# Starting the experts on eight complete tiles from a table made after 12 of 14 groups, with the last nine row scatters behind that start

### What does this kernel compute?

```python
h = tokens(images, W) + b                                  # [64*196, 192]
def attn(x):                                               # 12 heads of each token, 2 x 8 numbers each
    q, k, v = split(x @ W_attn.T)
    y = (softmax(q1 k1') v - lam * softmax(q2 k2') v) * (1 - LAMBDA_INIT)
    return y @ W_out.T
h = h + attn(layernorm(h))
def ffn(x):                                                # E = 4 experts, 192 -> 768 -> 192
    expert = argmax(softmax(x @ gate_w + gate_b - gate_center))
    return gelu(x @ w1[expert] + b1[expert]) @ w2[expert] + b2[expert]
h = h + ffn(layernorm(h))
```

### What was edited?

The table of tiles is made in two parts. After 12 of the 14 groups are placed, VectorE lists eight tiles whose 384 rows are already complete; the other 28 entries are made while the first tiles run. The rows of tiles 0 and 1 are loaded as soon as the scatters of those 12 groups have landed. The step loop ends nine steps sooner; the nine scatters that it then leaves are issued by GpSimd behind the normalisation of tile 1 and ahead of the outputs of tile 0. The products of weights and values of the last two tiles move from GpSimd to VectorE, and the output projection of the last four tiles comes one step later in TensorE's order. The experts' code becomes a class whose stages are called from the engines' attention code; the ranking of the last group stands between tile 0's up- and down-projection. To fit in the memory, buffers share space, so all four experts' weights are loaded and split at step 4, and GpSimd's first product waits until they are stored.

```diff
+EARLY_GROUPS = 12
+EARLY = 8
+SEGMENTS = 2 * E
...
                 load_patches(sp, c, a, 0, 0)
-                for e in range(2):
-                    load_raw(sp, c, a, e, e)
+                for e in range(E):
+                    load_raw(sp, c, a, e)
                 load_patches(sp, c, a, 1, GTOK)
...
-    SPLIT_IN = {4: (0, 1), N // 128 + 7: (2, 3)}
+    SPLIT_IN = {4: range(E)}
...
+    BY_VECTOR = (N // 128 - 2, N // 128 - 1)
+    TAIL = N // 128 - 4
...
-        av_prod = [sb(f"av_prod{i}", [128, HEADS * D]) for i in range(2)]
+        av_prod = [c["area"][:, i * HEADS * D:(i + 1) * HEADS * D] for i in range(2)]
...
+        SCATTERED = N // 128 + H1_AT + 1 - SCATTER_AT
...
-            for t in range(N // 128 + SCATTER_AT):
+            for t in range(N // 128 + H1_AT + 1):
                 step(t // STEPS, t % STEPS)
...
         @block.sync
...
+            for e in range(E):
                 sp.wait_ge(w_low, e + 1)
+                sp.dma_start(dram["w1_part"][e], c["w1_split"][e]).then_inc(w_stored, 16)
...
-            sp.wait_ge(table_done, 3)
+            sp.wait_ge(w_stored, 16 * E)
+            sp.wait_ge(w2_stored, 48 * E)
+            sp.wait_ge(early_done, 2)
+            expert = expert_of(sp, c, 0)
+            load_part(sp, c, dram, 0, expert)
+            load_w2(sp, c, dram, 0, expert)
+
+
+            for u, done in enumerate(scattered):
+                sp.wait_ge(done, 16 * ((EARLY_GROUPS + 1 - u // GT) // 2))
+            for j in range(2):
+                ex.load_rows(sp, j, first_row_of(sp, c, j))
+            expert = expert_of(sp, c, 1)
+            load_part(sp, c, dram, 1, expert)
+            load_w2(sp, c, dram, 1, expert)
+            ex.load_tile(sp, 2, 0)
+
+            sp.wait_ge(fill_set, 1)
             for e in range(E):
                 row = sp.value_load(fill_i[0:1, e:e + 1], min_val=0, max_val=ALL_ROWS - TILE)
                 sp.dma_start(dram["rows"][bass.ds(row, TILE), :].rearrange("(p i) d -> p i d", p=128),
                              pad[:]).then_inc(padded, 16)
+            for j in range(3, EARLY):
+                ex.load_tile(sp, j, j % 2)
+
+
+            sp.wait_ge(table_done, 2)
+            for done in scattered:
+                sp.wait_ge(done, 16 * (GROUPS // 2))
             sp.wait_ge(padded, 16 * (SPARE + E))
+            with sp.Fori(EARLY // 2, TILES // 2) as i:
+                for u in range(2):
+                    ex.load_tile(sp, i * 2 + u, u)
...
         @block.tensor
...
-                    pe.wait_ge(av_done, t.tile + 1)
-                    wait(pe, yt_copied, t.tile)
+                    if t.tile in BY_VECTOR:
+                        pe.wait_ge(value_done, BY_VECTOR.index(t.tile) + 1)
+                    else:
+                        pe.wait_ge(av_done, t.tile + 1)
+                    wait(pe, yt_copied, t.tile if t.tile <= TAIL else t.tile - 1)
...
+                output(At(i, u, OUT_AT + 1), True)
...
             loop(pe, step)
+
+
+            ex.transposes(pe, 0, 0)
+            ex.up(pe, 0, 0)
+            rank(GROUPS - 1)
+            ex.transposes(pe, 1, 1)
+            pe.wait_ge(base_done, GROUPS)
+            pe.wait_ge(slot_done, GROUPS)
+            ex.down(pe, 0, 0)
+            ex.tensor(pe)
...
         @block.vector
...
+                if i * STEPS + u == N // 128 + SCORE_AT:
+                    early(1)
...
+                if i * STEPS + u == N // 128 + SCORE_AT - 1:
+                    early(0)
+                t = At(i, u, AV_AT)
+                if t.there and t.tile in BY_VECTOR:
...
+                    v = qv[t.slot][:, 1, :].rearrange("p (k d) -> p k d", k=HEADS)
+                    w = weight_v[:, t.two * HEADS:(t.two + 1) * HEADS].rearrange("p h k -> p k h").unsqueeze(3)
+                    for at, h0, h1 in ((0, 0, HA), (HEADS * DA, HA, HEADS)):
+                        shape = [128, HEADS, h1 - h0, DV]
+                        piece = values(t)[:, at:at + HEADS * (h1 - h0) * DV]
+                        last = nc.vector.tensor_tensor(
+                            piece.rearrange("p (k h d) -> p k h d", k=HEADS, h=h1 - h0),
+                            w[:, :, h0:h1].broadcast_to(shape), v.unsqueeze(2).broadcast_to(shape), ALU.mult)
+                    last.then_inc(value_done, 1)
...
             loop(dve, step)
...
+            ex.stats(dve, 0, 0)
+            ex.normal(dve, 0, 0)
+            ex.split(dve, 0, 0)
+            ex.stats(dve, 1, 1)
+            last = At(0, N // 128 - 1, 0)
+            for part in range(5):
+                choose(last, part)
+            ex.normal(dve, 1, 1)
+            for part in range(3):
+                put(last, part)
+            nc.vector.tensor_copy(fill_i[:], c["next_row"][0:1, :]).then_inc(fill_set, 1)
+            ex.split(dve, 1, 1)
+            ex.finish(dve, 0, 0)
+            for j in range(1, 4):
+                ex.stats(dve, j + 1, (j + 1) % 2)
+                ex.normal(dve, j + 1, (j + 1) % 2)
+                ex.split(dve, j + 1, (j + 1) % 2)
+                ex.finish(dve, j, j % 2)
+                table(j - 1)
+            ex.vector(dve)
 
         @block.gpsimd
         def _(pool):
...
-                if t.there:
+                if t.there and t.tile not in BY_VECTOR:
+                    if t.tile == 0:
+
+                        pool.wait_ge(w_stored, 16 * E)
                     if not t.two:
...
+                    scatter(t)
+                if i * STEPS + u == N // 128 + H1_AT:
+                    ex.normal_pool(pool, 0, 0)
                 t = At(i, u, GATE_AT)
...
             loop(pool, step)
 
-        return scattered
+
+            ex.normal_pool(pool, 1, 1)
+            late = {0: range(SCATTERED, N // 128)}
+            for j in range(4):
+                if j:
+                    ex.normal_pool(pool, j + 1, (j + 1) % 2)
+                for tile in late.get(j, ()):
+                    scatter(At(0, tile, 0))
+                ex.write(pool, j, j % 2)
+            ex.pool(pool)
...
+    def normal_pool(self, pool, j, u):
+        nc, passed = self.nc, self.passed
+        wait(pool, self.mv_done, SLOTS * (j + 1), passed)
+        wait(pool, self.xn_done, SLOTS * j, passed)
+        nc.gpsimd.tensor_scalar(self.veps[:], self.mv[:, :, 1], EPS, None, ALU.add).then_inc(self.eps_done, 1)
+        wait(pool, self.eps_done, j + 1, passed)
+        nc.gpsimd.tensor_tensor(self.rstd[:], self.veps[:], self.neg_half[:].broadcast_to([128, SLOTS]),
+                                ALU.pow).then_inc(self.rstd_done, 1)
+        pool.wait_ge(self.w2_loaded[u], self.round_of(j, u, 16))
+        if not (isinstance(j, int) and j < 2):
+            wait(pool, self.written[u], (j - u) * (8 * SLOTS), passed)
+        nc.gpsimd.tensor_tensor(self.h1b2[u], self.x_in[u][:, :, 0:D],
+                                self.b2[u].unsqueeze(1).broadcast_to([128, SLOTS, D]),
+                                ALU.add).then_inc(self.h1b2_done, 1)
+        nc.gpsimd.tensor_copy(self.token[u][:], self.x_in[u][:, :, KB + DG]).then_inc(self.token_done, 1)
```

More of the change, by code:

```diff
@@ L321, in attend @@
         number = sb("number_f", [128, GT])
-        w1_high = [sb(f"w1_high{i}", [128, 2, HID]) for i in range(2)]
         pad = sb("pad", [128, SLOTS, ROW])
@@ L329, in attend @@
         over = sb("over", [1, E, LEAST_TILES])
-        tiles_to = sb("tiles_to", [1, E])
         tiles_of = sb("tiles_of", [1, E])
         index = sb("index", [1, TILES])
[L333 to L338, removed]
+        until = sb("until", [1, SEGMENTS, SEGMENTS])
+        jump = sb("jump", [1, SEGMENTS])
+        to_expert = sb("to_expert", [1, SEGMENTS])
+        complete = sb("complete", [1, E, EARLY])
+        complete_rows = sb("complete_rows", [1, E, EARLY])
+        segment = sb("segment", [1, SEGMENTS])
+        begin = sb("begin", [1, SEGMENTS + 1])
+        upto = sb("upto", [1, SEGMENTS, SEGMENTS])
+        ends = sb("ends", [1, SEGMENTS])
+        moved = sb("moved", [1, SEGMENTS])
+        ended = sb("ended", [1, TILES - EARLY, SEGMENTS])
+        ended_t = sb("ended_t", [1, TILES - EARLY, SEGMENTS])
+        shifted = sb("shifted", [1, TILES - EARLY])
         expert_i, row_i, fill_i = c["expert_i"], c["row_i"], c["fill_i"]
@@ L490, in step @@
                     mm.then_inc(yt_done, 1)
+                output(At(i, u, OUT_AT + 1), True)
                 t = At(i, u, PLACE_AT)
                 if t.there and t.last:
[L494 to L504, removed]
+                    rank(t.group)
                 t = At(i, u, QKV_AT)
@@ L518, in step, with rank, output @@
                     mm.then_inc(qkv_done, 1)
-                t = At(i, u, OUT_AT)
-                if t.there:
[L521 to L527, removed]
-            loop(pe, step)
+                output(At(i, u, OUT_AT), False)
+            def rank(group):
+                pe.wait_ge(chosen_done, group + 1)
+                wait(pe, base_done, group)
+                flat = chosen_b[:].rearrange("p j e -> p (j e)")
```

(157 more changed lines are left out.)

431 lines of the change are left out of this document (182 added, 249 removed).

### What does the profiler show before the change?

How to read it: one execution, slowest core, us unless ns; L and a number is a source line. 1 busy time by engine, 2 the same in 40 slices (tenths; PEclk the granted TensorE clock), 3 DMA queues, 4 the chain that set the end, 5 groups by cost and what they waited for, 6 DMA issues and landing times.

```text
span 1238.8 us, 24056 instructions
## 1 busy us (share of the span) xinstructions
PE 1125.1 (91%) x7728; PEld 1097.4 (89%) x7728; DVE 902.0 (73%) x1261; ACT 632.1 (51%) x2007; POOL 874.1 (71%) x851
## 2 busy tenths in 40 slices
PE   4789999999999999999999964299999999999995
PEld 3689999999999999999999963299999999999995
DVE  2699999999999999999999994244444444444441
ACT  0557666666666666666666641133343343333431
POOL 1177899999999999999999998335444454454452
PEclk9999999999999999999999987599999999999998
DMA  9872022031120220202200003777777777777770
GB/s 267 248 149 90 5 103 103 17 104 50 67 106 15 107 103 15 106 26 91 105 16 14 14 17 132 244 236 240 236 243 261 257 241 256 259 242 251 256 244 4
DMA packets 72209, 171.64 MB, mean 139 GB/s; under 512 B 23774, under 2 KB 45610, under 8 KB 67520
## 3 DMA queue, kind: packets, MB, share of 16 engines
q1 hardware_dynamic: 62240, 151.07, 37.5%
q0 software_dynamic: 9888, 19.54, 4.5%
HBM read 142.64 MB, written 31.68 MB: 141 GB/s over the span
## 4 chain that ended last, share of the span: by engine, by line
POOL 52%; PE 36%; issue 4%; DVE 2%; DMA 1%; ACT 1%; POOLq 0%; SPq 0%; DVEq 0%; ACTq 0%
POOL at_av_prod L800 34%; PE experts_p_oe L1096 17%; PE experts_p_he L1083 15%; POOL rows L814 8%; POOL at_weight L791 3%; POOL at_rstd L773 3%; PE experts_p_te L1072 2%; POOL at_rstd_h L773 2%; PE at_p_h L468 1%; DVE at_qk_prod L627 1%; POOL at_veps L771 1%; POOL at_shift L784 1%; DVE at_score L656 1%; DMA rows<-at_rows,at_slot 1%; PE at_p_yT L487 0%
## 5 line engine op out<-in xcount | busy, mean ns | idle before, releaser
L800 POOL TENSOR_TENSOR at_av_prod<-at_weight,at_qv 128x1536 f32<-128x1536 f32 x196 | 442.1, 2277 | 3.9
L627 DVE TENSOR_TENSOR at_qk_prod<-at_qv,at_p_qkv 128x2304 f32<-128x2304 f32 x98 | 249.9, 2550 | 14.8 <-ACT at_qv L604 9.4
L656 DVE TENSOR_REDUCE at_score<-at_qk_prod 128x288 f32<-128x2304 f32 x98 | 249.7, 2548 | 1.3
L1057 ACT ACTIVATE experts_hT<-experts_p_he,w 128x384 f32<-128x384 f32 x216 | 125.7, 582 | 231.4 <-PE experts_p_he L1083 226.7
L991 POOL DMA_INDIRECT out<-experts_y_out,experts_token x108 | 109.7, 1016 | 186.1 <-DVE experts_y_out L1038 177.3
L487 PE MATMUL at_p_yT<-ident,at_av_prod 128*128 128x128 f32 x1764 | 212.3, 275 | 13.0 <-POOL at_av_prod L800 12.9
L468 PE MATMUL at_p_h<-WT,x_sb 128*128 128x196 f32 x1176 | 214.5, 333 | 4.3 <-PEq L132 2.9
L1096 PE MATMUL experts_p_oe<-w,experts_hT 128*128 128x192 f32 x1296 | 216.6, 326 | 0.0
L487 PEld LDWEIGHTS at_p_yT<-ident,at_av_prod 128*128 128x128 f32 x1764 | 197.4, 143 | 14.7 <-POOL at_av_prod L800 14.7
L1096 PEld LDWEIGHTS experts_p_oe<-w,experts_hT 128*128 128x128 f32 x1296 | 209.8, 190 | 0.0
L1083 PE MATMUL experts_p_he<-experts_xn_part,w_part 128*128 128x384 f32 x1080 | 200.9, 344 | 1.8 <-DVE experts_xn_part L1026 1.8
(11 more groups left out here) (143 smaller groups left out, 1500.6 us busy)
## 6 DMA issues: line engine op xcount, KB each, us to landing
w_part<-w_part SPq DMA_DIRECT2D x36, 1536.0 KB, 6.5
x_sb<-xT SPq DMA_DIRECT2D x84, 448.0 KB
w<-w_rows SPq DMA_DIRECT2D x36, 675.0 KB, 3.9
experts_x_in<-rows SPq DMA_DIRECT2D x36, 288.0 KB, 3.3
experts_x_in<-rows SPq DMA_DIRECT2D x36, 103.5 KB, 3.1
w_part<-at_w_high SPq DMA_DIRECT2D x4, 768.0 KB, 4.7
w_part<-w SPq DMA_DIRECT2D x4, 768.0 KB, 6.4
w_rows<-w SPq DMA_DIRECT2D x4, 576.0 KB, 12.7
```

Source lines behind the costliest of these rows:

```text
L627: nc.vector.tensor_tensor(qk_prod[:], q.broadcast_to([128, HEADS, HEADS, DV]), k, ALU.mult).then_inc(qk_done, 1)
L656: nc.vector.reduce_sum(score[t.parity][:, t.two * HEADS:(t.two + 1) * HEADS] .rearrange("p h k s -> p (h k s)"), qk_prod[:].rearrange("p ( ...
L800: last = nc.gpsimd.tensor_tensor(piece.rearrange("p (k h d) -> p k h d", k=HEADS, h=h1 - h0), w[:, :, h0:h1].broadcast_to(shape), v.unsque ...
L1057: nc.scalar.activation(hT[:, m, :], p_h[(KH * u + m) % 4][:, 0:TILE], ACT.Gelu, bias=b1[u][:, m:m + 1]).then_inc(gelu_done, 1)
```

### How long did it take before?

| | |
|---|---|
| time, median of 3 (lowest to highest) | 1241.64 us (1241.33 to 1243.53) |
| profiled execution: its own time, and its span in the trace | 1240.77 us, 1238.8 us |
| TensorE matmul busy | 1125.1 us (91%) |
| VectorE busy | 902.0 us (73%) |
| GpSimd busy | 874.1 us (71%) |
| ScalarE busy | 632.1 us (51%) |
| chain that ended last | GpSimd 52%, TensorE 36%, issue 4%, VectorE 2% |

### Faster or slower?

Faster: a run takes 1.6% less time than it did.

| | before | with the change |
|---|---|---|
| time, median (lowest to highest) | 1241.49 us (1241.05 to 1243.53) | 1222.54 us (1221.53 to 1224.7) |
| ratio, 95% interval | | 0.9841 (0.9825 to 0.9857) |
| profiled execution: own time, span | 1240.77 us, 1238.8 us | 1224.7 us, 1223.0 us |

The kernel is 19 us faster. The profiled execution of the change is its slowest, 2.2 us above the median, so the trace has to account for 15.8 us of span; the other 3 us lie between executions.

A forecast was written before the change was run, and what follows sets the result against it. A serial chain at the seam between attention and experts, not an engine's work, was taken as the bound. A 33 us earlier first up-projection less 4 us given back made 29 us: 1212 us, range 1203 to 1223.

The forecast's parts named there:

- What is won or lost at the start of the experts is won or lost at the end: From 900 to 1200 us TensorE is busy without a gap, so a gain at the first up-projection reaches the end.
- The chain that the prediction wanted shortened: Between attention and experts: gates, nine GpSimd scatters, landing (6.45 us), row load (4.03 us) and normalisation follow each other.
- The start at 766.5 us: First up-projection forecast at about 766.5 us instead of 799.85, 33 us earlier, with rows there at about 758 us.
- the twelfth group's last scatter: Scatter on GpSimd that tile 0 hangs on, taken from the earlier trace at 744.52 us for 1.63 us.
- The wait between them: Between the twelfth group's last scatter and the row load: landing 6.45 us and issue about 1.6 us, assumed unchanged.
- The beginning: At the kernel's start, GpSimd's first product waits until four split weights are stored, estimated at 70 us; cost up to 1 us.
- The row load: Load of the first tiles' rows ahead of the first up-projection, assumed to take 4.03 us as before.
- VectorE's last products: Last two products moved to VectorE, free of the splits moved to the start; its part expected to end by about 753 us.
- Stalls behind the start: Costs to TensorE in the first expert tiles: ranks about 1 us, nine scatters 2 to 3 us.
- The nine scatters ahead of tile 0's outputs: 11.4 us on GpSimd ahead of tile 0's outputs and tile 2's normalisation, 2 to 3 us of it reaching TensorE.
- The ranks between the first up- and down-projection: Ranking work placed between tile 0's two projections, forecast to cost about 1 us.
- The strongest way to a slower end: Stores landing 40 us later than estimated; GpSimd carries some 35 us to the seam, time about 1247 us; slower 0.04.

### Why was the prediction right in its direction and 10 us too high in its gain?

**Outright.** The kernel became 19 us faster (1241.49 to 1222.54 us) because the first expert tile no longer waits for the gates, the row scatters and the landing of the last two groups: its up-projection starts at 772.32 us instead of 799.85. Between the attention's last output projection and that start lay 35.4 us in the kernel before and 7.6 us with the change. With the row load of the first tiles alone held back until that projection it was 12.5 us, and the kernel took 1228.22 us, still 15.3 us less than the kernel before (1243.54 us there). So some 23 us of the earlier start are waits that fell away, and 4.9 us are the load and the normalisation run beside the last attention tiles. Of the 27.5 us, 11.1 are given back in the first five intervals between tiles and 0.6 behind them, which leaves the 15.8 us by which the profiled spans differ.

What is won or lost at the start of the experts is won or lost at the end, as the prediction had it: with two experts' splits put later, with the comparison's operand in PSUM and with the rows issued ahead of the weights the first up-projection came 4.4, 2.9 and 2.8 us earlier and the profiled span was 5.0, 3.5 and 2.5 us shorter; with the load held back they were 7.3 us later and 5.8 us longer. The chain that the prediction wanted shortened was the right one. Its time, 1212 us in 1203 to 1223, is another matter: the range held by 0.5 us, less than single executions differ (1221.53 to 1224.7 us), and that is luck. Three costs were put too low and two were left out.

**The start at 766.5 us: 5.8 us too early.** The prediction counted from the twelfth group's last scatter (744.52 us) through its landing, the load and the normalisation. That scatter came at 748.78 us, and the load behind it took 8.80 us instead of 4.03. The wait between them was some 3 us shorter than forecast, which hid part of the error.

- *The beginning, forecast at up to 1 us, cost 4.3 us.* The forecast looked at the stores that GpSimd's first product waits for, and estimated them at 70 us against a product at 82.43 us. That product is the fourth; the first, which has the wait, started at 62.17 us in the kernel before. That this cost nothing is luck: with the change the first product starts at 66.53 us, right behind its operands, so the stores had landed by then. What cost was VectorE's splitting of two more experts' weights: while it ran, GpSimd's three tiny operations took 0.69, 2.57 and 1.73 us instead of 0.19, 0.73 and 0.20. With only these splits put behind the three operations, the first product of queries and keys came back from 48.92 to 45.01 us, and the first up-projection came 4.4 us earlier. The Trainium skill's page "SBUF — State Buffer", section "Who interferes with whom", says that a VectorE operation with two inputs in SBUF, or in a mode that uses two ports (it names tensor_scalar among those that can enter one), and a GpSimd operation that reads SBUF block each other for a whole instruction. The trace agrees: GpSimd's third operation ends with a two-input subtraction of VectorE, the first two with tensor_scalar operations; in which mode these ran no run here shows. The trace of the kernel before already held such a wait: a subtraction of the late splits took 4.38 us instead of 1.76, from 748.44 us, beside a product of GpSimd's that took 6.57 us instead of 4.47.
- *The row load.* The change issues tile 0's weights (2.2 MB) about 2 us ahead of the rows. With the order turned, the statistics started at 758.75 us instead of 764.35. The forecast took the load's 4.03 us from a trace in which the weights had been issued 6 us ahead of the rows.
- *The early table was not in the sum at all.* Its first comparison, 32 elements, took 4.55 us on VectorE, from 744.11 us, beside a product of GpSimd's that ran from 744.13 to 748.61 us. With the operand in PSUM it took 0.17 us and the first up-projection came 2.9 us earlier; then the scatter's landing set the start, as the forecast had it. VectorE's last products ended at 758.2 us, not at 753, by this wait and the late beginning.

**Stalls behind the start: 3 to 4 us forecast, 11.1 us measured.**

- *The nine scatters ahead of tile 0's outputs* were given 2 to 3 us. The interval from tile 1 to tile 2 grew by 5.71 us. TensorE's idle time there is 3.84 us, 0.8 above the forecast; the rest is mainly slower matmuls, twelve of which took 3.45 us instead of 2.11 behind the gap. With the scatters spread over four tiles the interval was 11.70 us and the time 1217.53 us.
- *The late table's parts on VectorE*, between one tile's output addition and a later tile's statistics, were left out of the sum. They cost 1.78 us from tile 2 to 3 and, with twelve slow matmuls (3.68 us) behind the gap, 3.75 us from tile 4 to 5. With the parts put ahead of the additions, where VectorE waits for TensorE anyway, these intervals were 11.81 and 11.70 us and the time 1218.42 us.
- *The ranks between the first up- and down-projection*, forecast at 1 us, cost nothing that shows: 13.91 us from tile 0 to 1 against 14.05.

**The strongest way to a slower end**, stores that land 40 us late, did not come about. What stays open: the 3 us between the profiled pair and the medians, and when TensorE's clock falls. Behind the same 1.9 us of idle time between tiles 4 and 5, twelve matmuls took 3.68 us with the change, at a granted clock of 0.54 (837.1 to 840.6 us), and 2.12 us with the rows held back and with the comparison's operand in PSUM. The interval was 15.48 us in the first case and 13.80 and 13.81 us in the others.

### What carries over to other kernels?

When a start is moved into a stretch that was full, price every operation that now runs there against what runs beside it: an operation's time in its old place, alone, is its lowest price. In an in-order engine ask what stands behind the inserted work, not how long it is; a 1.6 us table is free where the engine waits anyway, and it, like a run of nine scatters, costs TensorE time and clock where the next tile's operand stands behind them. Issue what is needed first ahead of what is large, even if the large load is ready to go earlier.

### What did the runs show of the hardware?

- A VectorE comparison of 32 elements took 4.55 us beside a GpSimd product of 128x1536 and 128x768 elements, and 0.17 us with one operand in PSUM; the next such operation, wholly within the same product, took 0.15 us. The Trainium skill's page "SBUF — State Buffer", section "Who interferes with whom", states this lock for two inputs in SBUF; the two runs agree with it. The wait was seen in both directions: VectorE held by GpSimd at 744 us, GpSimd by VectorE at 36 us. Such a wait is shown as busy time of the operation that waits, so idle time does not betray it: a mean duration does.
- An idle gap of 3.84 us on TensorE cost 5.71 us: the granted clock was 0.83 from 790 to 800 us, and twelve matmuls of the down-projection took 3.45 us behind the gap, against 2.11 us from 799.91 us on, at a granted clock of 1.00.
- The same 288 KB and 103.5 KB of rows landed in 8.80 us right behind 2.2 MB of weights, in 4.03 us when these had been issued 6 us earlier (the kernel before), in 3.42 us when 8 us earlier, and in 2.83 us when 14 us earlier.
